# A graph attention layer's exponential of a sum written as a product of exponentials

### What is the reference?

```python
h = jnp.einsum('bsf,of->bso', x, W)
f_i = h @ a1
f_j = h @ a2
e = f_i[:, :, None] + f_j[:, None, :]
e = jnp.where(e >= 0, e, ALPHA * e)          # ALPHA = 0.2
att = jnp.where(adj > 0, e, NEG)
att = jax.nn.softmax(att, axis=2)
h_prime = jnp.einsum('bij,bjo->bio', att, h)
x = _layernorm(x + h_prime)
```

### Which lines change?

The exponential of a maximum of two sums becomes a maximum of two exponentials, with the factor of f_j moved to h. The copies of fi and of the two columns for f_j out of PSUM become exponentials (with half of the old bias each); VectorE scales h by exp(f_j) while it reads it from PSUM, and the row's normaliser is the same factor in a column of hst. The eight exponentials of a batch are gone. So that a product can mask, VectorE turns each batch's masks in place to 1 and 0, in two passes of four tiles, once the first layer is done with them. The passes (keep0, keep1) stand at position 34; h1 on VectorE moves from 46 to 39.

```diff
-    40: [("exp0", -1)], 45: [("exp1", -1)], 48: [("exp2", -1)], 52: [("exp3", -1)], 54: [("exp4", -1)],
-    60: [("exp5", -1)], 62: [("v0", 1), ("exp6", -1), ("exp7", -1)], 63: [("v1", 1), ("mask0", 1)],
+    62: [("v0", 1)], 63: [("v1", 1), ("mask0", 1)],
...
-    26: [("stats2", -2)], 27: [("cc", 1)], 31: [("k1", 1)], 32: [("xsum", 1)], 34: [("aggr2", -2), ("h0", -1)],
+    26: [("stats2", -2)], 27: [("cc", 1)], 31: [("k1", 1)], 32: [("xsum", 1)], 34: [("aggr2", -2), ("keep0", -1), ("keep1", -1)], 33: [("h0", -1)],
     35: [("atts0", -1)], 38: [("atts1", -1)], 42: [("atts2", -1)], 45: [("atts3", -1)],
-    46: [("atts4", -1), ("h1", -1)], 54: [("atts5", -1)], 56: [("atts6", -1), ("norm2", -2)], 58: [("atts7", -1)],
+    39: [("h1", -1)], 46: [("atts4", -1)], 54: [("atts5", -1)], 56: [("atts6", -1), ("norm2", -2)], 58: [("atts7", -1)],
...
-    HW = D + 3
+    HW = D + 2
...
-                        pe.matmul(attention_of(me, k), att_of(j, k), hst[:, j, 0:D + 1], start=(j == 0), stop=False)
+                        pe.matmul(attention_of(me, k), att_of(j, k), hst[:, j, 1:D + 2], start=(j == 0), stop=False)
...
-            def exp_atts(b, j):
-                if j % 4 == 0:
-                    act.wait_ge(expbias_made, 2 * b + j // 4 + 1)
-                act.wait_ge(atts_summed, b * T + j + 1)
-                act.activation(atts[:, :, j, :], atts[:, :, j, :], ACT.Exp, bias=expbias[:, j:j + 1]).then_inc(atts_made, 1)
...
                         act.wait_ge(full[f"out{t}"], me)
                     view = ps[:].rearrange("p (k w) -> p k w", k=2)[:, :, 0:2 * (D + 2)]
-                    ins = act.activation(hst[:, 4 * k:4 * k + 4, 1:HW].rearrange("p (k t) w -> p k t w", k=2),
-                                         view.rearrange("p k (t w) -> p k t w", t=2), ACT.Copy)
+                    ins = act.activation(hst[:, 4 * k:4 * k + 4, 0:2].rearrange("p (k t) w -> p k t w", k=2),
+                                   view.rearrange("p k (t w) -> p k t w", t=2)[:, :, :, D:D + 2], ACT.Exp,
+                                         bias=bound[:])
                     if name == "h1":
                         at = HALF + 2 * (D + 2)
                         act.wait_ge(hsum_split, me)
                         ins = act.activation(hsum[:], ps[0:SUMS, at:at + D], ACT.Copy, scale=TINY)
+                    ins.then_inc(keys_made, 1)
+                    return
                 elif name == "fi":
                     act.wait_ge(full["wo"], me + 1)
-                    ins = act.activation(fi_all[:], ps[:], ACT.Copy)
+                    act.wait_ge(bound_made, 1)
+                    ins = act.activation(fi_all[:], ps[:], ACT.Exp, bias=bound[:])
...
                 dve.scalar_tensor_tensor(out=atts[:, :, j, :], in0=fi_all[:].rearrange("p (q n) -> p q n", q=4),
-                                         scalar=hst[:, j, D + 1:D + 2],
+                                         scalar=hst[:, j, 0:1],
                                          in1=masks[b % 2][:, j].rearrange("p (q n) -> p q n", q=4), op0=ALU.max,
-                                         op1=ALU.subtract).then_inc(atts_summed, 1)
+                                         op1=ALU.mult).then_inc(atts_made, 1)
+
+            def scale_keys(b, k):
+                name = f"h{k}"
+                dve.wait_ge(keys_made, 2 * b + k + 1)
+                view = slot_of(name, b)[:].rearrange("p (k w) -> p k w", k=2)[:, :, 0:2 * (D + 2)]
+                for i in range(2):
+                    at = slice(4 * k + 2 * i, 4 * k + 2 * i + 2)
+                    ins = dve.tensor_tensor(hst[:, at, 2:HW], view[:, i].rearrange("p (t w) -> p t w", t=2)[:, :, 0:D],
+                                            hst[:, at, 1:2].to_broadcast([128, 2, D]), ALU.mult)
+                ins.then_inc(taken[name], 1)
+
+            def keep_mask(b, k):
+
+                dve.wait_ge(exp_done, (b + 1) * UNITS)
+                at = masks[b % 2][:, 4 * k:4 * k + 4]
+                link(dve.tensor_scalar(at, at, 0.0, None, ALU.is_equal))
...
-                    k = int(name[1])
-                    dve.wait_ge(taken[name], me + 1)
-                    dve.wait_ge(atts_made, me * T)
-                    dve.tensor_scalar(expbias[:, 4 * k:4 * k + 4], hst[:, 4 * k:4 * k + 4, D + 2], bound[:], None,
-                                      ALU.add).then_inc(expbias_made, 1)
+                    scale_keys(me, int(name[1]))
+                elif name[:4] == "keep":
+                    keep_mask(me, int(name[4]))
...
-                dve.tensor_scalar(bound[:], uroot[:], -HIGHEST, EXPONENT, ALU.mult, ALU.add)
+                dve.tensor_scalar(bound[:], uroot[:], -HIGHEST / 2.0, EXPONENT / 2.0, ALU.mult, ALU.add)
```

More of the change, by code:

```diff
@@ L200, in build_fast @@
         x1sum = sb("x1sum", [D, 1], F32)
-        expbias = sb("expbias", [128, T], F32)
         hsum = sb("hsum", [SUMS, D], F32)
@@ L269, in build_fast @@
         rstd_made = [sem(f"rstd{i}_made") for i in range(3)]
-        expbias_made = sem("expbias_made")
         hsum_split = sem("hsum_split")
-        atts_summed = sem("atts_summed")
+        keys_made = sem("keys_made")
         atts_made = sem("atts_made")
@@ L518, in job @@
                     for j in range(T):
-                        pe.matmul(to, att_of(j, k), hst[:, j, 0:D + 1], start=(j == 0), stop=False)
+                        pe.matmul(to, att_of(j, k), hst[:, j, 1:D + 2], start=(j == 0), stop=False)
                     pe.matmul(to, pick[:], hparts[:], start=False, stop=True).then_inc(full[name], 1)
@@ L607, in keep_busy @@
                 for _ in range(times):
-                    pe.matmul(to[:, 0:HALF], same[:], masks[(B - 1) % 2][:, 0, 0:HALF], **kw)
+                    pe.matmul(to[:, 0:HALF], same[:], masks[(B - 2) % 2][:, 0, 0:HALF], **kw)
             pe.wait_ge(pool_step, 1)
@@ L646, in make_mask @@
                 if b > 1:
-                    act.wait_ge(atts_summed, (b - 1) * T)
+                    act.wait_ge(atts_made, (b - 1) * T)
                 m = t % RAW
@@ L659, in read_acc @@
                 else:
-                    act.wait_ge(atts_summed, b * T)
+                    act.wait_ge(atts_made, b * T)
                 act.activation(ctxT[g], acc[:], ACT.Identity, bias=vbias[b % 2][:, g:g + 1]).then_inc(acc_read, 1)
-            def exp_atts(b, j):
-                if j % 4 == 0:
-                    act.wait_ge(expbias_made, 2 * b + j // 4 + 1)
-                act.wait_ge(atts_summed, b * T + j + 1)
-                act.activation(atts[:, :, j, :], atts[:, :, j, :], ACT.Exp, bias=expbias[:, j:j + 1]).then_inc(atts_made, 1)
             def job(name, me):
@@ L675, in job @@
                     make_mask(me, int(name[4]))
-                    return
-                if name[:3] == "exp":
-                    exp_atts(me, int(name[3]))
                     return
@@ L714, in job @@
                     k = int(name[1])
-                    act.wait_ge(atts_summed, me * T)
-                    act.wait_ge(expbias_made, 2 * me)
+                    act.wait_ge(atts_made, me * T)
+                    act.wait_ge(bound_made, 1)
                     for t in range(T):
@@ L869, in sum_atts @@
                 dve.scalar_tensor_tensor(out=atts[:, :, j, :], in0=fi_all[:].rearrange("p (q n) -> p q n", q=4),
-                                         scalar=hst[:, j, D + 1:D + 2],
+                                         scalar=hst[:, j, 0:1],
                                          in1=masks[b % 2][:, j].rearrange("p (q n) -> p q n", q=4), op0=ALU.max,
-                                         op1=ALU.subtract).then_inc(atts_summed, 1)
+                                         op1=ALU.mult).then_inc(atts_made, 1)
[12 more added lines that the diff above has]
+                link(dve.tensor_scalar(at, at, 0.0, None, ALU.is_equal))
             def make_mask(b, t):
                 if b > 1:
-                    dve.wait_ge(atts_summed, (b - 1) * T)
+                    dve.wait_ge(atts_made, (b - 1) * T)
                 m = t % RAW
@@ L1027, in _ @@
             dve.memset(hparts[:], 0.0)
-            dve.memset(hst[:, :, 0:1], 1.0)
             for i in range(2):
```

### What did one profiled run look like?

One profiled execution on the slowest core, in us unless ns is written; L12 is line 12 of the kernel. 1 busy time (PEld: TensorE's weight loads), 2 busy tenths in 40 slices (PEclk: granted clock), 3 DMA queues, 4 the chain that ended last, 5 costly groups with the idle time before them and its releaser, 6 DMA issues.

```text
span 888.2 us, 19518 instructions
## 1 busy us (share of the span) xinstructions
PE 820.3 (92%) x7647; PEld 401.2 (45%) x7680; DVE 698.0 (79%) x1141; ACT 702.5 (79%) x766; POOL 120.4 (14%) x92
## 2 busy tenths in 40 slices
PE   6299999999999999999999999999999999998982
PEld 4023334335643366334643357333653346433862
DVE  5178779797787977988788986989779887788473
ACT  2399899998679986899779996899769996899050
POOL 4000100030003020021001220131000220122040
PEclk9589999999999999999999999999999999999997
DMA  4546617451265124452364223761363422401001
GB/s 152 138 152 172 142 50 192 144 106 48 90 172 147 48 78 138 134 131 61 108 157 147 45 84 124 174 133 37 108 152 118 102 84 69 112 2 49 1 13 39
DMA packets 51779, 92.16 MB, mean 104 GB/s; under 512 B 3729, under 2 KB 20882, under 8 KB 51666
## 3 DMA queue, kind: packets, MB, share of 16 engines
q1 hardware_dynamic: 51682, 90.85, 38.9%
HBM read 67.63 MB, written 23.20 MB: 102 GB/s over the span
## 4 chain that ended last, share of the span: by engine, by line
PE 69%; ACT 15%; issue 9%; DVE 5%; POOL 0%; POOLq 0%; ACTq 0%; DVEq 0%
PE acc L475 18%; PE slot L519 12%; ACT weights L642 11%; PE slot L442 9%; PE slot L451 9%; PE slot L530 3%; PE slot L447 3%; PE slot L454 2%; ACT atts L668 2%; PE slot L567 2%; DVE x L930 2%; PE slot L581 2%; PE slot L557 2%; PE slot L589 2%; PE slot L573 1%
## 5 line engine op out<-in xcount | busy, mean ns | idle before, releaser
L642 ACT ACTIVATE weights<-slot 128x1024 f32<-128x1024 f32 x504 | 491.8, 1040 | 77.9 <-PE slot L451 40.2
L854 DVE SCALAR_TENSOR_TENSOR weights<-mask,weights 128x1024 f32<-128x1024 bf16 x336 | 403.1, 1234 | 53.8 <-ACT weights L642 43.7
L475 PE MATMUL acc<-weights,vst 128*17 128x512 f32 x2048 | 244.1, 595 | 0.1
L442 PE MATMUL slot<-qst,kst 97*32 97x512 bf16 x2240 | 160.7, 383 | 5.8 <-ACT weights L642 5.2
L451 PE MATMUL slot<-qst,kst 97*128 97x512 bf16 x464 | 133.6, 389 | 26.8 <-issue 15.4
L519 PEld LDWEIGHTS slot<-hst,atts 128*128 128x128 f32 x896 | 106.8, 191 | 17.4 <-ACT weights L642 9.6
L519 PE MATMUL slot<-hst,atts 128*128 128x129 f32 x896 | 110.5, 276 | 3.2 <-issue 1.7
L475 PEld LDWEIGHTS acc<-weights,vst 128*17 128x17 f32 x2048 | 52.4, 97 | 120.9 <-issue 98.9
L442 PEld LDWEIGHTS slot<-qst,kst 97*32 97x32 bf16 x2240 | 50.0, 95 | 115.7 <-ACT weights L642 49.4
L869 DVE SCALAR_TENSOR_TENSOR atts<-turn,hst,mask 128x1024 f32<-128x1024 f32 x64 | 82.9, 1319 | 23.6 <-DMA k_scratch<-atts 17.2
L791 POOL TENSOR_TENSOR rstd<-vareps,exponent 128x4 f32<-128x4 f32 (+1 forms) x24 | 29.3, 1222 | 465.8 <-DVE vareps L925 465.8
(11 more groups left out here) (135 smaller groups left out, 684.7 us busy)
## 6 DMA issues: line engine op xcount, KB each, us to landing
raw<-in_adjT SPq DMA_DIRECT2D x64, 512.0 KB, 3.7
q_scratch<-atts SPq DMA_DIRECT2D x48, 256.0 KB
qst<-q_scratch SPq DMA_DIRECT2D x16, 768.0 KB
k_scratch<-atts SPq DMA_DIRECT2D x24, 256.0 KB
kst<-k_scratch SPq DMA_DIRECT2D x16, 384.0 KB
xT_sb<-in_xT SPq DMA_DIRECT2D x8, 512.0 KB, 4.5
kst<-k_scratch SPq DMA_DIRECT2D x16, 256.0 KB
x_sb<-in_x SPq DMA_DIRECT2D x8, 512.0 KB, 4.6
```

The costliest lines, as they stand in the source:

```text
L442: mm = pe.matmul(ps[rows, cols], kst[:, h, keys], qst[:, h, cols], start=True, stop=not by_pe)
L475: mm = pe.matmul(acc[VW * i:VW * i + HD + 1, cols], vst[b % 2][:, t, g * HG + i], weights[:, HG * buffer(b, n) + i, cols], start=(t == 0), ...
L642: act.activation(to, ps[:], ACT.Exp, scale=SCALE).then_inc(exp_done, 1)
L854: dve.scalar_tensor_tensor(out=to, in0=masks[b % 2][:, n % T], scalar=0.0, in1=at, op0=ALU.is_equal, op1=ALU.mult).then_inc(masked, 1)
```

### How fast was the old version?

| what | value |
|---|---|
| median of three runs | 889.64 us |
| the profiled execution: its span, beside its own time | 888.2 us; own time not listed apart from the three runs |
| TensorE busy | 820.3 us, 92% |
| ScalarE busy | 702.5 us, 79% |
| VectorE busy | 698.0 us, 79% |
| GpSimd busy | 120.4 us, 14% |
| chain that ended last | PE 69%, ACT 15%, issue 9%, DVE 5% |
| granted TensorE clock | full from 50 to 840 us, 0.69 of it before, 0.87 after |

### What did the forecast say?

ScalarE was taken to pace the kernel narrowly, with TensorE close behind; 14 us gained over seven batches, less 2 for denser VectorE work and an even tail, took 889.6 to 878 us, range 864 to 894.

### What happened to the run time?

Slower: a run takes 2.9% more time than it did.

| | before | after |
|---|---|---|
| median | 889.25 us (4 runs, 888.62 to 889.78) | 914.63 us (4 runs, 914.31 to 916.05) |
| ratio | | 1.0286, 95% interval 1.0271 to 1.0300: slower |
| span of the profiled execution | 888.2 us | 912.5 us |
| ScalarE busy | 702.5 us | 635.9 us |
| VectorE busy | 698.0 us | 726.8 us |

What follows compares the result with a forecast made beforehand.

Steps and rivals of the forecast that it cites:

- ScalarE would be relieved, and its waits with it: Around the second layer: 64 exponentials of 1.201 us go, 9.6 us a batch; ScalarE falls to about 77 us a batch.
- VectorE's addition: Per batch on VectorE: four products out of PSUM, roughly 0.35 us each, less two additions of 0.23, about 1 us; two mask passes.
- Its way to the slow side: Mask passes take 2.7 us or more, weights reach TensorE late; batches lose 1 us each, tail 3: 900 us; slower 0.21.
- The mask passes: at most 2.7 us each, partly free: Just ahead of VectorE's first sum, which idles 2.1 us a batch: 2 of the passes' 2 to 5 us are free.
- Two of 2.5 to 4 us of slack a batch would come back: Before TensorE alone sets the pace: 2 us a batch return, 14 us over seven full batches; VectorE gives 2 back in all.
- The tail would come out even: In the tail one exponential of latency (1.2 us) goes, and mask passes and products add about as much.

### Why was the prediction wrong?

Forecast was 878 us, faster, in a range of 864 to 894; measured were 914.6 us against 889.3, slower by 2.9%.

The main cause: the change moved the release of a PSUM slot from ScalarE, which copied h out at once, to VectorE, which multiplies h while reading it and reaches that operation some 4 us late. TensorE needs the slot three uses later and stood still for up to 4.2 us a batch, 27.6 us in seven batches; in the tail it stood 4.7 us, where it had stood 2.8 before. With the release given back to ScalarE, which copies h out, and VectorE's scaling kept (now in SBUF), the kernel took 885.2 us, 29 less. With only the release moved behind two small VectorE operations in the kernel before, and these put where the changed kernel has its scaling, it took 929.3 us, 39 more. With the scaling of h0 two operations earlier in VectorE's queue it took 895.7 us and the wait fell to 14.7 us.

- **ScalarE would be relieved, and its waits with it.** Right in kind, too large in size. Its busy time fell by 66.6 us, 8.3 a batch, where the forecast took off 9.6 (64 exponentials of 1.201 us) and counted on shorter copies besides. The length of one exponential includes its overlap with its neighbour on ScalarE: three of the first layer's in a row, 1.040 us each on average, took 2.85 us. TensorE's waits for its exponentials ahead of scores fell from 13.8 us to 4.1.
- **VectorE's addition was costed only as work.** This step failed. The forecast listed four products out of PSUM of about 0.35 us (0.415 measured), took off two small additions and counted "about 1 us" a batch, but put what waits for their end at nothing, without a reason. Its way to the slow side, 900 us, was that the mask passes are slow and the weights reach TensorE late. What came late was the empty slot. The diff showed it: the signal that the slot is taken moved from the copy on ScalarE to the last product on VectorE.
- **The mask passes: at most 2.7 us each, partly free.** Right: 1.223 us for 4096 bf16 elements, under half of the bound, and VectorE's idle time of 17.2 us for a DMA ahead of the sums is gone (13.1 us for ScalarE's copy of fi stand there instead). The Trainium skill, "VectorE: DVE Perf Modes", section "The perf-mode tier table (the rule you actually need)", puts an operation of one bf16 tensor in SBUF and a constant in the 4x mode; the 3.3 elements a nanosecond of this trace, against 1.5 for a product of two bf16 tensors, agree. Leaving the passes out of the changed kernel brings its time from 914.6 to only 912.3 us, and the wait for the slot stays at 27.6 us. With the slot freed in time, leaving them out is worth 3.6 us, 881.6 against 885.2.
- **Two of 2.5 to 4 us of slack a batch would come back.** The 97.48 us of 100 that TensorE was busy leave 2.5; no row gives the 4. Two was too much, even with the slot freed in time: then a steady batch takes 101.6 us instead of 102.2, a gain of 0.6, and 101.0 with the mask passes left out too. With the slot freed in time TensorE is busy 97.3 us of the same window of 100, so the slack is still there. In the chain VectorE's maskings stand where ScalarE's exponentials stood, and VectorE is busy 88.9 us instead of 85.5; how the rest of the expected gain divides was not measured.
- **The tail would come out even.** It grew by 2.8 us, 41.5 against 38.7. TensorE's first output matmul there waits 4.7 us, until VectorE has scaled h, where it waited 2.8 for an exponential, as h1's slot is one that the last outputs reuse; with ScalarE freeing the slots the tail is 40.3 us, and 38.7 without the mask passes too, which there stand ahead of the first sum.
- **The clock.** Not in the forecast. Behind each of the seven waits of the changed kernel TensorE ran some 3 us or more at 1.2 GHz, and the matmuls of fi took 2.5 to 3.4 us instead of 1.88. With the scaling of h0 two operations earlier, six waits of about 1.9 us were left, beside three shorter ones: three of the six were followed by the half clock and 2.9 to 3.6 us for fi, three by 1.88 us. The loss at the place is thus larger than the wait that the profile lists: in the batch shown, the copy of fi came 18.24 us behind the copy of x1T instead of 12.36, 5.9 us later for a wait of 4.2. It was partly made up: from the copy of fi to the next batch's copy of x1T the changed kernel took 87.5 us against 89.8.

### What carries over to other kernels?

When a read of PSUM moves to another engine, the price is not only the read but when that engine gets to it: look in the diff for every signal that frees a buffer, and read from the timeline how far behind the new engine runs there. If a slower consumer must do the arithmetic, let the engine that is on time copy the tile out and free the slot; here 0.6 us of copying, twice a batch, was worth 29 us. An engine that leads the chain by little is replaced by the next one as soon as it is relieved, so the gain to expect is at most the distance to the next limit in that stretch, not the work removed; here it was 0.6 us a batch, with the slot freed in time, for 7.5 us of work taken off ScalarE.

### What did the runs show of the hardware?

- TensorE's granted clock fell from 1.0 to 0.5 at the end of each of six standstills of about 4.2 us in the middle of steady work, and stayed there for 3 us or more of new matmuls. Six standstills of about 1.9 us at the same place, in the kernel with the scaling of h0 two operations earlier, were followed by the half clock three times and by the full clock three times.
- A comparison with a constant, bf16 to bf16 in place in SBUF, took 1.223 us for 4096 elements a partition; the product of two bf16 tensors took 0.682 us for 1024. So per element the one with a single tensor operand was more than twice as fast.
- ScalarE's copy of fi with an exponential in place of a plain copy, out of PSUM, took 1.11 us against 1.02 for 1024 elements. A bias tensor came with it in the same edit, so which of the two cost the 0.09 us is not shown.
